# Reordering the preparation of a gather-fed recommendation kernel: loads, compares, first copy and table pieces

## What was changed

The ids and the histories of group 0 come in one load. Group 0's key preparation does less ahead of its first sort step. On ScalarE the comparisons of all three parts (`rank_signs`) stand ahead of the splits, chunk 0 is copied when it has landed, and the bf16 pieces of the table are made behind the first copies. VectorE only subtracts pieces, behind its first product. TensorE transposes the levels ahead of the fifteen matmuls for the ranks. On VectorE the weight arithmetic, the third sort step and the extraction of the user and item rows (`extract`) stand ahead of the plan. SyncE passes on the landing of the first four chunks before it waits for the plan.

```diff
@@ sync
-            sp.dma_start(ids_nat[:, :, :], a["ids"]).then_inc(ids_loaded, 16)
-            sp.dma_start(hist_nat[:, 0, :], grouped(a["history"])[:, 0, :]).then_inc(hist_loaded[0], 16)
+            sp.dma_start(first[:, :], a["first"]).then_inc(first_loaded, 16)
             sp.dma_start(cst[:, :], a["consts"]).then_inc(consts_loaded, 16)
...
+            sp.dma_start(aw[:, :], a["attention"]).then_inc(weights_loaded, 16)
             sp.dma_start(plan_c[:, :], a["plan_consts"]).then_inc(plan_loaded, 16)
             sp.dma_start(side_nat[:, :, :], grouped(a["side"])).then_inc(side_loaded, 16)
-            sp.dma_start(aw[:, :], a["attention"]).then_inc(weights_loaded, 16)
             sp.dma_start(mw[:, :], a["mlp"]).then_inc(mlp_loaded, 16)
-            sp.wait_ge(slots_ready, 2)
-            total = load_total(sp)
-            rounds = sp.snap((total + (DEPTH - 1)) // DEPTH)
...
                 sp.sem_inc(landed, 1)
                 if p:
                     refill(p, p)
+            sp.wait_ge(slots_ready, 2)
+            total = load_total(sp)
+            rounds = sp.snap((total + (DEPTH - 1)) // DEPTH)
@@ scalar
             act.wait_ge(consts_loaded, 16)
-            for k in range(4):
+            act.wait_ge(first_loaded, 16)
+            act.activation(sign_in[:, 0, :], hist_0, ACT.Sign, bias=c_below, scale=-1.0).then_inc(signs_ready, 1)
+            for k in range(1, 4):
...
-            rank_signs(1)
-            split(1)
-            rank_signs(2)
-            rank_signs(3)
-            split(2)
-            split(3)
-
...
-            act.wait_ge(weights_loaded, 16)
-            act.wait_ge(mlp_loaded, 16)
-            act.wait_ge(bias_done, 1)
-            act.activation(bias_last[:, :], psM0[0:D, 0:1], ACT.Identity, bias=b0[0:D, :]).then_inc(bias_read, 1)
-            act.wait_ge(pool_zeroed, 1)
-            act.wait_ge(zeroed, 1)
-            act.wait_ge(parts_ready, 1)
+            rank_signs(1)
+            rank_signs(2)
+            rank_signs(3)
...
             act.wait_ge(landed, 1)
             copy_hist(0)
+            split(1)
+            split(2)
+            split(3)
+            act.wait_ge(weights_loaded, 16)
+            act.wait_ge(pool_zeroed, 1)
             act.wait_ge(ui_ready, 1)
             copy_rows(0, 0)
+            act.wait_ge(bias_done, 1)
+            act.activation(bias_last[:, :], psM0[0:D, 0:1], ACT.Identity, bias=b0[0:D, :]).then_inc(bias_read, 1)
+            act.wait_ge(transposed, 1)
+            act.activation(hT[:, :], psT[:, :], ACT.Copy).then_inc(hT_ready, 1)
             with act.Fori(0, 1) as z:
                 keep_item(z)
-            act.wait_ge(transposed, 1)
-            act.activation(hT[:, :], psT[:, :], ACT.Copy).then_inc(hT_ready, 1)
+            act.wait_ge(mlp_loaded, 16)
+            act.activation(tab_parts[:, :, 0:CD], tab, ACT.Copy).then_inc(tab_step, 1)
+            for k in range(1, 3):
+                act.wait_ge(tab_rested, k)
+                act.activation(tab_parts[:, :, k * CD:(k + 1) * CD], tab_rest[:, k - 1, :, :], ACT.Copy
+                               ).then_inc(tab_step, 1)
@@ tensor
-            ins.then_inc(reach_done, 1)
+            pe.transpose(psS[0:1, 0:P], level[:, 0:1], ident).then_inc(reach_done, 1)
             for g in range(G1):
                 ins = pe.matmul(psV[:, 0:W + 1], half_w[:, :], above[:, g, :], start=False, stop=(g == G1 - 1))
             ins.then_inc(ranked_done, 1)
-            pe.transpose(psS[0:1, 0:P], level[:, 0:1], ident).then_inc(reach_done, 1)
+            pe.wait_ge(weights_loaded, 16)
+            pe.wait_ge(w_ready, 1)
+            pe.matmul(psM0[0:D, 0:1], w_hist[0:D, 0:D], last_col, start=True, stop=True).then_inc(bias_done, 1)
...
-            pe.matmul(psT[0:1, 0:T], ones[:, :], in_group[:, :], start=True, stop=True).then_inc(slots_summed, 1)
...
+            pe.matmul(psL2[0:1, 0:T], ones[:, :], in_group[:, :], start=True, stop=True).then_inc(slots_summed, 1)
@@ vector
-            dve.wait_ge(ids_loaded, 16)
+            dve.wait_ge(first_loaded, 16)
+            chain(dve.tensor_scalar(z_0[:, :], hist_0, float(LAST), -float(NH), ALU.min, ALU.max))
...
-            dve.wait_ge(hist_loaded[0], 16)
-            chain(dve.tensor_scalar(key_row[:, :], hist_nat[:, 0, :], float(LAST), -float(NH), ALU.min, ALU.max))
-            chain(dve.tensor_copy(moved[:, 0:L], key_row[:, :]))
-            prepare(0, moved[:, 0:L], 0.0, 0)
+            prepare(0, z_0[:, :], 0.0, 0)
+            dve.tensor_scalar(key_row[:, :], key[:, 0:L], LAST_KEY, None, ALU.is_le).then_inc(prep_step, 1)
+            chain(dve.tensor_scalar(has[:, :], key[:, L:W], LAST_KEY, None, ALU.is_gt))
             dve.wait_ge(pool_zeroed, 1)
-            count_last(0, 0)
-            dve.wait_ge(prep_step, 10)
-            dve.sem_inc(prep_step, PREP - 10)
             sort_step(0, idx[0][:, :])
+            dve.wait_ge(prep_step, 5)
+            chain(dve.tensor_reduce(n_last[:, 0:1], key_row[:, :], AX.X, ALU.add))
+            dve.sem_inc(prep_step, PREP - 5)
             sort_step(1, idx[1][:, :])
...
+            dve.wait_ge(weights_loaded, 16)
+            dve.tensor_tensor(w_hist, w_hist, w_diff, ALU.add)
...
+            sort_step(2, idx[2][:, :])
+            dve.wait_ge(landed, 1)
+            with dve.Fori(0, 1) as z:
+                extract(z, 0)
+
+            dve.wait_ge(plan_loaded, 16)
+            dve.wait_ge(reach_done, 1)
...
+            sort_step(3, idx[3][:, :])
+            dve.wait_ge(chunks_done, 1)
...
+            with dve.Fori(0, 1) as z:
+                n_first = load_chunks(dve, z)
+                with dve.Fori(4, n_first) as c:
+                    sort_step(c)
...
-            dve.wait_ge(mlp_loaded, 16)
-            rest = tab
-            for k in range(3):
-                part = tab_parts[:, :, k * CD:(k + 1) * CD]
-                chain(dve.tensor_copy(part, rest))
-                if k < 2:
-                    chain(dve.tensor_copy(tab_part[:, :, :], part))
-                    chain(dve.tensor_tensor(tab_rest[:, :, :], rest, tab_part[:, :, :], ALU.subtract))
-                    rest = tab_rest[:, :, :]
...
+            def rest_of_tab(k):
+
+                dve.wait_ge(tab_step, k)
+                dve.tensor_tensor(tab_rest[:, k - 1, :, :], tab if k == 1 else tab_rest[:, 0, :, :],
+                                  tab_parts[:, :, (k - 1) * CD:k * CD], ALU.subtract).then_inc(tab_rested, 1)
...
-            dve.wait_ge(landed, 1)
             with dve.Fori(0, 1) as z:
-                extract(z, 0)
                 dve.wait_ge(item_kept, z + 1)
                 times_item(z, z, first=True)
+            dve.wait_ge(mlp_loaded, 16)
+            rest_of_tab(1)
+            rest_of_tab(2)
```

More of the change, by code:

```diff
@@ L102, in sem @@
             return ctx.enter_context(nc.semaphore(name))
-        ids_nat = sb("ids_nat", [P, 4, G], I32)
+        first = sb("first", [P, 4 * G + L], I32)
+        ids_nat = first[:, 0:4 * G].rearrange("p (k g) -> p k g", k=4)
+        hist_0 = first[:, 4 * G:4 * G + L]
         hist_nat = sb("hist_nat", [P, G, L], I32)
@@ L185, in build @@
         key = sb("key", [P, W])
+        z_0 = sb("z_0", [P, L])
         key_wrap = sb("key_wrap", [P, L])
@@ L239, in build @@
         tab_parts = sb("tab_parts", [P, NV + 1, 3 * CD], BF16)
-        tab_part = sb("tab_part", [P, NV + 1, CD])
-        tab_rest = sb("tab_rest", [P, NV + 1, CD])
+        tab_rest = sb("tab_rest", [P, 2, NV + 1, CD])
         hot = sb("hot", [P, NV + 1, P], BF16)
@@ L258, in build @@
         last_ps = psS[:, 16:17]
-        ids_loaded = sem("ids_loaded")
-        hist_loaded = [sem(f"hist_loaded{k}") for k in range(4)]
+        first_loaded = sem("first_loaded")
+        hist_loaded = [None] + [sem(f"hist_loaded{k}") for k in range(1, 4)]
         consts_loaded = sem("consts_loaded")
@@ L266, in build @@
         mlp_loaded = sem("mlp_loaded")
-        zeroed = sem("zeroed")
         pool_zeroed = sem("pool_zeroed")
@@ L284, in build @@
         bias_read = sem("bias_read")
-        parts_ready = sem("parts_ready")
+        tab_step = sem("tab_step")
+        tab_rested = sem("tab_rested")
         pick_ready = sem("pick_ready")
@@ L790, in _ @@
             transpose_rows()
+            pe.wait_ge(mlp_loaded, 16)
             with pe.Fori(0, 1) as z:
@@ L891, in sort_step @@
                 dve.sem_inc(sorting, 1)
-            dve.wait_ge(hist_loaded[0], 16)
-            chain(dve.tensor_scalar(key_row[:, :], hist_nat[:, 0, :], float(LAST), -float(NH), ALU.min, ALU.max))
-            chain(dve.tensor_copy(moved[:, 0:L], key_row[:, :]))
-            prepare(0, moved[:, 0:L], 0.0, 0)
+            prepare(0, z_0[:, :], 0.0, 0)
+            dve.tensor_scalar(key_row[:, :], key[:, 0:L], LAST_KEY, None, ALU.is_le).then_inc(prep_step, 1)
+            chain(dve.tensor_scalar(has[:, :], key[:, L:W], LAST_KEY, None, ALU.is_gt))
             dve.wait_ge(pool_zeroed, 1)
-            count_last(0, 0)
```

(65 more changed lines are left out.)

## The program it belongs to

```python
u_emb = user_W[user_id]; i_emb = item_W[item_id]
c_emb = cat_W[item_category]; d_emb = dur_W[item_dur_bkt]
hist = hist_W[history_seq]                       # 2048 x 200 x 64, table of 62501 rows
t = i_emb[:, None, :]; tb = broadcast_to(t, hist.shape)
feat = concatenate([hist, tb, hist * t, hist - t], axis=-1)
h = relu(feat @ aW0 + ab0); h = relu(h @ aW1 + ab1)
scores = (h @ aW2 + ab2)[..., 0]
scores = where(history_seq == 0, -1e9, scores)
w = softmax(scores, axis=-1)
pooled = einsum('bl,bld->bd', w, hist)
x = concatenate([u_emb, i_emb, c_emb, d_emb, user_dense, item_dense, pooled], axis=-1)
h = relu(x @ mW0 + mb0); h = relu(h @ mW1 + mb1)
return sigmoid((h @ mW2 + mb2)[..., 0])
```

## The kernel as it stood

| what | value |
|---|---|
| time, median of 3 runs | 1108.54 us (1106.11 to 1109.11) |
| profiled execution, its own time | 1115.64 us |
| its span | 1113.4 us |
| GpSimd busy | 809.2 us (73%), 804 gathers of 997 ns in the mean |
| TensorE, VectorE, ScalarE busy | 780.3, 676.8, 407.9 us |
| idle of GpSimd before gathers, after plain issue | 241.6 us, 793 times, 0.3 us each |
| idle of GpSimd before gathers, released by `rows_x` copies | 21.8 us, 7 times |
| chain that ended last | GpSimd 42%, issue 23%, TensorE 5% |
| mean granted TensorE clock | 0.827 |

### Its profile

One profiled execution on the slowest core, in us unless ns is written; L12 is line 12 of the kernel. 1 busy time (PEld: TensorE's weight loads), 2 busy tenths in 40 slices (PEclk: granted clock), 3 DMA queues, 4 the chain that ended last, 5 costly groups with the idle time before them and its releaser, 6 DMA issues.

```text
span 1113.4 us, 16995 instructions
## 1 busy us (share of the span) xinstructions
PE 780.3 (70%) x3417; PEld 442.5 (40%) x3418; DVE 676.8 (61%) x2055; ACT 407.9 (37%) x909; POOL 809.2 (73%) x812
## 2 busy tenths in 40 slices
PE   3247886675765786678778767766677878767776
PEld 1124343353433444335344434434344544434443
DVE  7677766356564674756657574646666475756544
ACT  5214543333333343343434333333333333433333
POOL 6737777777777777777777777777777777777750
PEclk9668997779887878877887988778898777888877
DMA  4103411211111111111111111111111111111110
GB/s 136 26 11 25 25 26 24 26 28 24 26 25 25 26 25 26 25 27 26 24 27 26 26 25 26 24 26 26 24 27 24 26 25 26 24 26 24 25 23 0
DMA packets 42759, 30.37 MB, mean 27 GB/s; under 512 B 28848, under 2 KB 28992, under 8 KB 42752
## 3 DMA queue, kind: packets, MB, share of 16 engines
q0 software_dynamic: 25728, 26.40, 14.5%
q1 hardware_dynamic: 17024, 3.90, 1.6%
HBM read 29.79 MB, written 0.01 MB: 27 GB/s over the span
## 4 chain that ended last, share of the span: by engine, by line
POOL 42%; issue 23%; PE 5%; POOLq 4%; DVE 2%; ACT 1%; DMA 1%; DVEq 0%; ACTq 0%; SPq 0%
POOL hist_in L435 42%; POOLq L452 3%; DMA hist_in<-in_table,idx 1%; PE psL L668 1%; PE psL L740 1%; PE psT L656 1%; PE psL L673 1%; DVE hot L1115 0%; PE psL L747 0%; POOLq L457 0%; PE psS L769 0%; PE psV L723 0%; ACT h L544 0%; POOLq L450 0%; DVE prod L1049 0%
## 5 line engine op out<-in xcount | busy, mean ns | idle before, releaser
L435 POOL DMA_INDIRECT hist_in<-in_table,idx x804 | 801.9, 997 | 269.9 <-issue 241.6
L656 PE MATMUL psT<-cst,hist_pe 128*128 128x128 f32 x432 | 86.8, 334 | 168.3 <-ACT hist_pe L517 168.2
L668 PE MATMUL psL<-itemT,aw 128*128 (+1 forms) x216 | 161.6, 841 | 1.9 <-ACT itemT L528 1.2
L1040 DVE TENSOR_TENSOR pT<-psT,itemT 128x512 f32<-128x512 f32 x108 | 74.7, 692 | 139.4 <-ACT hT L559 125.1
L673 PE MATMUL psL<-hT,aw 128*128 128x512 f32 x216 | 150.9, 787 | 0.0
L1049 DVE TENSOR_TENSOR prod<-rows_x,e 128x585 f32<-128x585 f32 x108 | 83.3, 771 | 106.0 <-issue 56.3
L1054 DVE TENSOR_REDUCE rows_x<-prod 128x585 f32 x108 | 129.7, 1201 | 16.8 <-DVE prod L1049 12.2
L656 PEld LDWEIGHTS psT<-cst,hist_pe 128*128 128x128 f32 x432 | 54.9, 163 | 213.7 <-ACT hist_pe L517 194.2
L517 ACT ACTIVATE hist_pe<-hist_in 128x512 f32 (+1 forms) x108 | 67.6, 626 | 168.1 <-SPq L420 149.6
L740 PE MATMUL psL<-pT,aw 128*128 128x512 f32 x214 | 126.3, 675 | 4.0 <-DVE pT L1040 2.2
L747 PE MATMUL psL<-h,aw 128*64 128x256 f32 x428 | 73.6, 424 | 76.2 <-ACT h L544 76.2
(11 more groups left out here) (200 smaller groups left out, 1057.9 us busy)
## 6 DMA issues: line engine op xcount, KB each, us to landing
hist_in<-in_table,idx POOLq DMA_INDIRECT x804, 2.4
idx<-rows_all SPq DMA_DIRECT2D x108, 4.0 KB
hist_nat<-in_history SPq DMA_DIRECT2D x3, 500.0 KB, 6.0
mw<-in_mlp SPq DMA_DIRECT2D x1, 658.5 KB, 7.4
aw<-in_attention SPq DMA_DIRECT2D x1, 420.5 KB, 6.5
cst<-in_consts SPq DMA_DIRECT2D x1, 348.5 KB, 3.2
side_nat<-in_side SPq DMA_DIRECT2D x1, 272.0 KB, 6.7
hist_nat<-in_history SPq DMA_DIRECT2D x1, 100.0 KB, 2.5
```

Of the source, the lines that this page charges most:

```text
L435: pool.indirect_dma_start(out=hist_in[:, p, j, :], out_offset=None, in_=a["table"], in_offset=bass.IndirectOffsetOnAxis(ap=idx[p][:, j:j + ...
L656: ins = pe.transpose(psT[:, q * P:(q + 1) * P], hist_pe[:, q * P:(q + 1) * P], ident)
L668: pe.matmul(psL1[:, :].rearrange("p (q n) -> p q n", q=PAIRS), w_item, item, start=True, stop=False)
L1040: dve.tensor_tensor(pT[:, :].rearrange("p (q n) -> p q n", q=PAIRS), psT[:, :].rearrange("p (q n) -> p q n", q=PAIRS), item, ALU.mult).the ...
```

## Measured

The edit saved 1.0% of the run time.

The changed kernel takes 1096.77 us in the median (1094.67 to 1098.74, 4 runs) against 1108.61 us of the kernel before on the same chip: ratio 0.9897, 95% interval 0.9871 to 0.9924, so 11.4 us shorter. On another chip the two took 1097.13 and 1109.61 us, ratio 0.9896 (0.9858 to 0.9934).

What follows compares the result with a forecast made beforehand. GpSimd's gathers bound the steady part; VectorE's first product sets their shift. Terms 3.9 + 2.7 + 1.9 + 2 + 1.7 - 1 = 11.2 us shorter gave 1097.5 us, range 1093 to 1102 us.

Steps and rivals of the forecast that it cites:

- The wait of 18 us before chunk 4: GpSimd's gathers: 18.01 us wait for ScalarE's copy of chunk 0 would vanish, without bringing 18 us.
- the extraction and the waits around it: VectorE's preparation: extracting user and item rows, with waits around it, leaves the path to the first product, 2.7 us.
- the splitting of the category table: VectorE's preparation: splitting the table, 65.92 to 69.84 us, leaves the path to the first product, 3.9 us.
- the subtractions: VectorE, behind its first product: two subtractions of table pieces cost 1 us, set against the gains.
- the wait on the transposed level: VectorE's preparation: its 1.87 us wait goes, as the level's transpose now stands ahead of fifteen matmuls.
- the weights and sort step: VectorE: weight arithmetic and a sort step move into idle time before the reach comparison, an estimated 2 us saved later.
- the slot sums: VectorE's preparation: filling the wait for the slot sums saves 0.7 us.
- the first term: VectorE's preparation: extraction of user and item rows and the waits around it, 2.7 us saved.
- 1 us from the shorter way to the first sort: VectorE's preparation: a shorter way to the first sort step saves about 1 us.
- The new wait: GpSimd before chunk 5, which needs the copy of chunk 1: a wait of some 5 us should appear.
- The 2 us before chunk 9: GpSimd's gathers: the wait before chunk 9, 2.23 us in the kernel before, should remain.
- The way to the other side: Gathers and long VectorE operations overlap and slow each other; first product no earlier than 72.53 us, time stays 1109 us.

## Afterwards

### Why the prediction was right, and which step of it missed

The forecast was 1097.5 us (1093 to 1102); 1096.77 us was measured. A chunk is up to eight gathers, and GpSimd may refill the buffer of chunk 0 with chunk 4 only when ScalarE has copied chunk 0; chunks 1 and 5 hang together in the same way.

- **The wait of 18 us before chunk 4 is not the gain.** The forecast said it would go and not bring 18 us, as chunk 5 needs the copy of chunk 1, and that copy stands behind VectorE's first product. With only the early copies moved, chunk 4 started 17.7 us earlier, 9.88 us of waiting appeared before chunk 5, and the kernel took 1108.19 us against 1111.16 us. With the copy that frees the first buffer put back late in the changed kernel, chunk 4 started 8.3 us later and chunk 9 only 2.9 us later.
- **The main cause is that VectorE ends its preparation earlier.** Its first product starts at 62.06 instead of 72.53 us, and the first gather of chunk 9 comes 10.9 and 10.2 us earlier in two pairs of traces. In every kernel where chunk 5 waits (the changed one, the one with the early copies alone, with the early copies and the bf16 pieces of the category table made on ScalarE, and the changed one with the loads and the key preparation of before), its first gather starts 8.2 to 8.4 us behind the first product. The time fell by 11.4 us (interval 8.4 to 14.3, the ratios times 1108.61 us). The last gather came 17.7 us earlier in the first pair and 10.1 us in the second; the 6.8 us that the first pair gains behind chunk 9 are the scatter of gathers that VectorE stretched (41.9 against 35.2 us), and without them that part takes 917.5 us in both kernels. So the gain lies in the preparation.
- **The terms.** For the extraction and the waits around it 2.7 us were forecast; with the early copies alone the product moved from 72.53 to 69.86 us, 2.7 us. For the splitting of the category table 3.9 us were forecast and 1 us for the subtractions set against it; with ScalarE making its pieces too the product moved to 66.08 us, 3.8 us, and the first gather of chunk 9 from 116.36 to 112.08 us, 4.3 us, so that cost of 1 us did not show. For the wait on the transposed level, the weights and sort step, and the slot sums, 1.9 + 2 + 0.7 = 4.6 us were forecast. The changed kernel with the loads and the key preparation of before has its product at 61.45 us, 4.6 us earlier still. Within that, the 0.7 us was misplaced: the wait for the slot sums is 0.69 us where it was 0.75. The times agree with the first term (2.8 us, 0.2 to 5.3). They don't resolve the others: the early copies and the moved table have the ratio 0.9897 by themselves (0.9869 to 0.9926), as the whole change has.
- **The step that failed: 1 us from the shorter way to the first sort.** The first gather does start 0.96 us earlier, but nothing downstream follows. Work put behind the first sort steps stands ahead of the ranks on the same engine: with the two loads and the whole key preparation put back ahead of the first sort, the comparison `reach` comes at 29.86 us instead of 30.37, and the product 0.6 us earlier. At most 0.2 us of this is the moved work. Another 0.36 us is idle time of VectorE at 15.8 us, which the kernel with the old order doesn't have, and its cause stays open. The term was mis-signed for the product and nil for chunk 9.
- **What was luck.** The terms without the subtractions put the product 12.2 us earlier; it came 10.5 us earlier, mostly by the failed 1 us. The copy of chunk 1 came 10.9 us earlier, near the forecast sum of 11.2 us, because the subtractions cost nothing and because of two effects that the forecast did not have: TensorE began the product's matmul 0.7 us behind the product instead of 3.0, and then TensorE and ScalarE took 1.9 us longer to the copy.
- **The new wait** before chunk 5 was forecast at some 5 us and is 3.73. The 2 us before chunk 9 should remain, and 1.84 and 3.20 us did.
- **The way to the other side**, gathers and VectorE's long operations slowing each other, exists in one direction only here: it stretches gathers (below) and did not hold up VectorE, whose long operations took the time of before, 3.27, 3.33, 3.32 and 2.16 us.

### What to carry to other kernels

A producer's longest idle time was worth only the part that the next buffer could also use. Follow the release one buffer further, to the engine whose first output sets it, and sum what leaves that engine's path. Work moved "behind the first result" of an in-order engine still stands ahead of everything that follows there, so an earlier first gather alone is no gain.

### What the runs showed of the hardware

**A gather stretched to the end of a VectorE operation.** In the changed kernel two gathers of chunks 3 and 4 took 3.68 and 2.58 us instead of 0.94. The timeline of both engines:

```profile
49.74 3.27 DVE L1010 TENSOR_TENSOR v<-wide_f,v 128x3000 bf16<-128x3000 f32 x1
50.16 3.68 POOL L436 DMA_INDIRECT hist_in<-in_table,idx  x1 [0.30 <-issue]
53.05 3.33 DVE L1013 TENSOR_TENSOR wide_f<-same,psV 128x3045 f32<-128x3045 bf16 x1
54.14 0.94 POOL L436 DMA_INDIRECT hist_in<-in_table,idx  x1 [0.30 <-issue]
...
56.41 3.32 DVE L1016 TENSOR_REDUCE rank<-wide_f 128x15 f32<-128x3045 f32 x1
56.64 0.94 POOL L436 DMA_INDIRECT hist_in<-in_table,idx  x1 [0.30 <-issue]
...
59.98 2.16 DVE L1022 TENSOR_TENSOR pick<-rank,cst 128x1920 bf16<-128x1920 f32 x1
60.38 2.58 POOL L436 DMA_INDIRECT hist_in<-in_table,idx  x1 [0.30 <-issue]
```

Each stretched gather ends 0.8 us behind the VectorE operation that was running when it started (53.84 against 53.01, 62.96 against 62.14 us). Both of those operations read two tiles of SBUF. Beside the operation that reads one of its inputs from PSUM (53.05 us) and beside the reduction (56.41 us), gathers took 0.94 us. The same holds through the eight traces of this case: of 321 gathers that took over 1.15 us, 320 end 0.8 us behind a `tensor_tensor` of VectorE with two SBUF inputs, most often `prod` or `pick`, and beside `pT`, which reads PSUM, gathers took 0.94 us. From chunk 9 on this costs 35.2 to 41.9 us of an execution, and it is what makes two executions differ there. The Trainium skill, page "SBUF — State Buffer", states in section "Who interferes with whom" that an operation of VectorE with two SBUF inputs contends with one of GpSimd that reads SBUF, and in section "SBUF: two separate sides" that the one that starts first holds the shared ports and the other blocks fully; this trace agrees, with the pair of 3.68 and 0.94 us. Here the stretch fell mostly into the slack before chunk 5. With that slack gone, in the kernel where the copy of chunk 0 comes late, a gather of 2.98 us at 93.35 us went straight into the gathers behind it.

**VectorE's first operation on loaded data ended with GpSimd's memsets.** VectorE's first operation on loaded data began at 3.08 us and took 4.84 us for 200 elements per partition, to 7.92 us; GpSimd's last memset ended at 7.81 us. The clip of the same 200 entries took 0.26 us in the kernel before, at 9.55 us. In the kernel before, the first operations on loaded data likewise took from 2.55 to 7.88 us, so the one load instead of two did not start the chain earlier. That the memsets are the cause is likely and not shown: no kernel here moved them.

```profile
4.76 3.05 POOL L442 MEMSET rows_all<- 128x3536 int32 x1
```

```profile
3.08 4.84 DVE L839 TENSOR_SCALAR z<-first 128x200 f32<-128x200 int32 x1 [0.87 <-DMA first<-in_first]
```

**The earlier matmuls met a lower clock.** In the kernel before, TensorE had two pairs of 512-column matmuls right ahead of the product's, and its granted clock was 0.53 in the mean from 72 to 77 us and 1.00 (2.4 GHz) from 77 us on. In the changed kernel those stood 20 us ahead, TensorE was idle for 19.6 us, and the clock was 0.50 (1.2 GHz) up to 68 us, so that the transposes between chunk 1's copies took 1.12 us instead of 0.66. The timeline of the product's matmuls and of the four transposes, before and after:

```profile
75.56 1.59 PE L740 MATMUL psL<-pT,aw 128*128 128x512 f32 x2
...
78.72 0.66 PE L656 MATMUL psT<-cst,hist_pe 128*128 128x128 f32 x4
```

```profile
62.80 2.07 PE L743 MATMUL psL<-pT,aw 128*128 128x512 f32 x2 [19.58 <-DVE pT L1045]
...
67.34 1.12 PE L659 MATMUL psT<-cst,hist_pe 128*128 128x128 f32 x4
```

The layer-1 activation behind the first product came 12.05 us earlier than before (77.18 to 65.13), as the item and history matmuls were already done; the copy of chunk 1 came 10.9 us earlier. The 1.1 us between the two went in this stretch, and the product's own matmuls took 2.07 us instead of 1.59.
